# First weights of seven stages fetched by the stage ahead of each

## What was changed

The first weights of the two rotary stages, of the ternary, the scan and the causal stage are issued at the start of the refresh ahead of each. Those of the value projections are issued at the start of the rotary stages. Two semaphores that live as long as the program count the loads. The rotary weights get tiles of their own, which are now allocated over the refresh as well; the other weights lie in `qT`. Loads that came in two or more parts (ternary, scan) come in one, and the remaining loads of a stage move up in its queue.

```diff
+    def load_early(self, sp, *pairs):
+        for into, of in pairs:
+            sp.dma_start(into, of).then_inc(self.early_in, 16)
+            self.early_count += 16
+    def load_values(self, sp, into, wv):
+        for half in range(2):
+            sp.dma_start(into[:, half], self.dram[wv][half].rearrange("(c p) n -> p c n", p=P)).then_inc(self.values_in, 16)
+            self.values_count += 16
...
+        if early:
+            @block.sync
+            def _(sp):
+                net.load_early(sp, *early)
...
+Rotary = namedtuple("Rotary", "w tabs loads")
+def rotary_weights(net, tag, chunks, names, mem):
+    d = net.dram
+    w = net.sb(tag + "_w", [P, len(names), KC, chunks * P], ctx=mem)
+    tabs = net.sb(tag + "_rope", [P, 2, S], ctx=mem)
+    loads = [(w[:, n], d[name].rearrange("(c p) n -> p c n", p=P)) for n, name in enumerate(names)]
+    return Rotary(w, tabs, loads + [(tabs[:], d[tag + "_rope"])])
+def value_weights(net, F):
+    return net.qT[:].rearrange("p c n -> p (c n)")[:, 0:2 * KC * F].rearrange("p (o c n) -> p o c n", o=2, c=KC)
...
+        form = rotary_computed if len(rotary.loads) == 5 else rotary_moved
+        form(net, tag, chunks, rotary, (qT, kT), wv, HEADS // 2 * width)
+        attend_pairs(net, tag, width, chunks, extra_bias, qT, kT, ahead)
...
-            for n in range(4):
-                sp.dma_start(w[:, n], d[wts[n]].rearrange("(c p) n -> p c n", p=P)).then_inc((wq_in, wk_in)[n // 2], 16)
-            sp.dma_start(tabs[:], d[tag + "_rope"]).then_inc(tab_in, 16)
+            net.load_values(sp, value_weights(net, F), wv)
         @block.tensor
         def _(pe):
+            pe.wait_ge(net.early_in, loaded)
             for n, (t, c, h) in enumerate(UNITS):
-                if c == h == 0:
-                    pe.wait_ge((wq_in, wk_in)[t], 32)
...
-            dve.wait_ge(tab_in, 16)
+            dve.wait_ge(net.early_in, loaded)
...
-            for t in range(2):
-                sp.dma_start(w[:, t], d[wts[t]].rearrange("(c p) n -> p c n", p=P)).then_inc((wq_in, wk_in)[t], 16)
-            sp.dma_start(tabs[:], d[tag + "_rope"]).then_inc(tab_in, 16)
+            net.load_values(sp, value_weights(net, F), wv)
...
-            for half in range(2):
-                sp.dma_start(w[:, half], d[wv][half].rearrange("(c p) n -> p c n", p=P)).then_inc(w_in, 16)
...
-            pe.wait_ge(w_in, 32)
+            pe.wait_ge(net.values_in, loaded)
...
+def causal_weights(net):
+    w = held(net, 3 * KC * D).rearrange("p (m c n) -> p m c n", m=3, c=KC)
+    return Rows(w, [(w[:, n], net.dram["L3_attn_W" + x].rearrange("(c p) n -> p c n", p=P)) for n, x in enumerate("qkv")])
...
-            sp.dma_start(w[:, 1], d["L3_attn_Wk"].rearrange("(c p) n -> p c n", p=P)).then_inc(wk_in, 16)
-            sp.dma_start(w[:, 0], d["L3_attn_Wq"].rearrange("(c p) n -> p c n", p=P)).then_inc(wq_in, 16)
             sp.dma_start(cols[:, 0], d["L3_attn_bq"]).then_inc(bias_in, 16)
             sp.dma_start(cols[:, 1], d["L3_attn_bk"]).then_inc(bias_in, 16)
-            sp.dma_start(w[:, 2], d["L3_attn_Wv"].rearrange("(c p) n -> p c n", p=P)).then_inc(wv_in, 16)
...
+            pe.wait_ge(net.early_in, loaded)
             project(0)
-            pe.wait_ge(wv_in, 16)
...
+def held(net, n):
+    return net.qT[:].rearrange("p c n -> p (c n)")[:, 0:n]
+def ternary_rows(net):
+    w = held(net, 8 * D).rearrange("p (t n) -> p t n", n=D)
+    return Rows(w, [(w, net.dram["L1_ffn_w_fc"].rearrange("(t p) n -> p t n", p=P))])
...
-            for n, name in enumerate(("L1_ffn_w_fc", "L1_ffn_w_proj")):
-                rows = d[name].rearrange("(t p) n -> p t n", p=P)
-                for h in range(2):
-                    sp.dma_start(w[n][:, part(n, h)], rows[:, part(n, h)]).then_inc(w_in[n][h], 16)
-                if n == 0:
-                    sp.dma_start(v[:], d["L1_ffn_v"]).then_inc(rank_in, 16)
-                    sp.dma_start(fbT[:], d["L1_ffn_fbT"]).then_inc(rank_in, 16)
-                    sp.dma_start(uT[:], d["L1_ffn_uT"]).then_inc(rank_in, 16)
-                    sp.dma_start(gate[:], spread(d["L1_ffn_gate"], (R, 1))).then_inc(rank_in, 16)
+            sp.dma_start(v[:], d["L1_ffn_v"]).then_inc(rank_in, 16)
+            sp.dma_start(fbT[:], d["L1_ffn_fbT"]).then_inc(rank_in, 16)
+            sp.dma_start(uT[:], d["L1_ffn_uT"]).then_inc(rank_in, 16)
+            sp.dma_start(gate[:], spread(d["L1_ffn_gate"], (R, 1))).then_inc(rank_in, 16)
+            rows = d["L1_ffn_w_proj"].rearrange("(t p) n -> p t n", p=P)
+            for h in range(2):
...
-                dve.wait_ge(w_in[n][h], 16)
+                if n == 0:
+                    dve.wait_ge(net.early_in, loaded)
+                else:
+                    dve.wait_ge(pr_in[h], 16)
...
+def scan_weights(net):
+    w = held(net, KC * 6 * P).rearrange("p (c n) -> p c n", c=KC)
+    return Rows(w, [(w, net.dram["L2_attn_W_in"].rearrange("(c p) n -> p c n", p=P))])
...
-            w_rows = d["L2_attn_W_in"].rearrange("(c p) n -> p c n", p=P)
-            sp.dma_start(w[:, :, 4 * P:], w_rows[:, :, 4 * P:]).then_inc(w_in, 16)
             sp.dma_start(bcols[:], d["L2_attn_b_in"]).then_inc(tables_in, 16)
             sp.dma_start(lb[:], d["L2_attn_lb"]).then_inc(tables_in, 16)
-            sp.wait_ge(w_in, 16)
-            sp.dma_start(w[:, :, 0:4 * P], w_rows[:, :, 0:4 * P]).then_inc(w_in, 16)
         @block.tensor
         def _(pe):
+            pe.wait_ge(net.early_in, loaded)
             for n in range(12):
-                if n % 4 == 0 and n <= 4:
-                    pe.wait_ge(w_in, 16 + 4 * n)
...
-        refresh(net, "na0", add=out_of_cross)
-        self_attention(net, "a0", 16, 2, ["L0_q", "L0_qr", "L0_k", "L0_kr", "L0_v"], "alibi", ("L0_proj", "L0_proj_b"))
+        with ExitStack() as mem:
+            rotary = rotary_weights(net, "a0", 2, ["L0_q", "L0_qr", "L0_k", "L0_kr"], mem)
+            refresh(net, "na0", add=out_of_cross, early=rotary.loads)
+            self_attention(net, "a0", 16, 2, rotary, "L0_v", "alibi", ("L0_proj", "L0_proj_b"))
...
         with net.eight_chunks("act_a1"), ExitStack() as mem:
             wo = net.sb("pa1_w", [P, 8, D], ctx=mem)
-            self_attention(net, "a1", 64, 8, ["L1_q", "L1_k", "L1_v"], "band", ("L1_attn_Wo", None, wo))
-            refresh(net, "nf1", add=Add("L1_attn_Wo", None, 8, None, wo))
+            rotary = rotary_weights(net, "a1", 8, ["L1_q", "L1_k"], mem)
+            refresh(net, "na1", add=out_of_cross, early=rotary.loads)
+            self_attention(net, "a1", 64, 8, rotary, "L1_v", "band", ("L1_attn_Wo", None, wo))
+            first = ternary_rows(net)
+            refresh(net, "nf1", add=Add("L1_attn_Wo", None, 8, None, wo), early=first.loads)
         with net.eight_chunks("act_f1"), ExitStack() as mem:
             wprT = net.sb("wprT", [P, 8, D], ctx=mem)
...
-        refresh(net, "na2", add=out_of_cross)
+        first = scan_weights(net)
+        refresh(net, "na2", add=out_of_cross, early=first.loads)
...
-        refresh(net, "na3", add=out_of_cross)
-        causal_attention(net, "a3")
+        first = causal_weights(net)
+        refresh(net, "na3", add=out_of_cross, early=first.loads)
+        causal_attention(net, "a3", first)
         refresh(net, "nf3")
```

More of the change, by code:

```diff
@@ L70, in __init__ @@
         self.next_count = 0
+        self.early_in = nc.alloc_semaphore("early_in")
+        self.early_count = 0
+        self.values_in = nc.alloc_semaphore("values_in")
+        self.values_count = 0
         whole = [ctx.enter_context(nc.psum_tensor(f"banks{i}", [P, 2048], F32)) for i in range(2)]
@@ L180, with refresh @@
 Query = namedtuple("Query", "w bias mask")
-def refresh(net, tag, add=None, xn=None):
+def refresh(net, tag, add=None, xn=None, early=()):
     nc, d = net.nc, net.dram
@@ L914, in _, with self_attention, rotary_computed @@
                 cycle(k)
-def self_attention(net, tag, width, chunks, wts, extra_bias, ahead):
+Rotary = namedtuple("Rotary", "w tabs loads")
[7 more added lines that the diff above has]
+    return net.qT[:].rearrange("p c n -> p (c n)")[:, 0:2 * KC * F].rearrange("p (o c n) -> p o c n", o=2, c=KC)
+def self_attention(net, tag, width, chunks, rotary, wv, extra_bias, ahead):
     with ExitStack() as mem:
-        F = chunks * P
         qT = net.sb(tag + "_qT", [P, chunks, TOK], ctx=mem)
         kT = net.sb(tag + "_kT", [P, chunks, TOK], ctx=mem)
[L927 to L934, removed]
+        form = rotary_computed if len(rotary.loads) == 5 else rotary_moved
+        form(net, tag, chunks, rotary, (qT, kT), wv, HEADS // 2 * width)
+        attend_pairs(net, tag, width, chunks, extra_bias, qT, kT, ahead)
+def rotary_computed(net, tag, chunks, rotary, outs, wv, F):
     nc, d = net.nc, net.dram
     UNITS = [(t, c, h) for t in range(2) for c in range(chunks) for h in range(2)]
[L938 to L941, removed]
+    with ExitStack() as mem, stage(nc, "full taken rotated") as (block, full, taken, rotated):
```

(99 more changed lines are left out.)

## What the kernel has to compute

```python
x = x + _L0_xattn_ref(_layernorm(x, axis=-1), ctx_1024, ...)
x = x + _L0_attn_ref(_layernorm(x, axis=-1), ...)    # rotary, heads of 16, distance bias
x = x + _L0_ffn_ref(_layernorm(x, axis=-1), ...)
x = x + _L1_xattn_ref(_layernorm(x, axis=-1), ctx_1024, ctx_1024, ...)
x = x + _L1_attn_ref(_layernorm(x, axis=-1), ...)    # rotary, heads of 64, band mask
x = x + _L1_ffn_ref(_layernorm(x, axis=-1), ...)     # ternary weights, rounded on the chip
x = x + _L2_xattn_ref(_layernorm(x, axis=-1), ctx_1024, ctx_1024, ...)
x = x + _L2_attn_ref(_layernorm(x, axis=-1), ...)    # gated scan in both directions
x = x + _L2_ffn_ref(_layernorm(x, axis=-1), ...)
x = x + _L3_xattn_ref(_layernorm(x, axis=-1), ctx_1024, ...)
x = x + _L3_attn_ref(_layernorm(x, axis=-1), ...)    # one head, causal
x = x + _L3_ffn_ref(_layernorm(x, axis=-1), ...)
```

## The kernel as it stood

| | |
|---|---|
| time, median of three runs | 4281.98 us |
| time of the profiled execution | 4287.8 us |
| its span | 4286.0 us |
| TensorE busy in matmuls | 3780.5 us (88%) |
| VectorE / ScalarE / GpSimd busy | 2310.3 / 1775.5 / 778.6 us |
| mean rate of all DMA | 78 GB/s |
| first attention stage: ScalarE masks the queries | 767.18 to 771.07 us, one operation pair of 3.89 us |
| first attention stage: first eviction of values | at 771.27 us, after 0.20 us of waiting for TensorE |
| second refresh stage of a cross attention | about 2090.6 to 2105.4 us |
| matmuls of the first rotary stage | 733.5 to 763.8 us |
| matmuls of the second rotary stage | 2111.5 to 2169.7 us |
| loads of the second rotary stage's two 1 MB weights, issue to landing | 5.4 and 7.5 us |

### Its profile

The page is one execution under the profiler, slowest core; times in us unless marked ns, Lnnn a source line. Parts: engine busy times, 40 slices in busy tenths (PEclk is TensorE's granted clock), DMA queues, the critical chain, the costliest instruction groups (busy, mean ns, idle before and its releaser), DMA issues. The chain is left out here.

```text
span 4286.0 us, 141799 instructions
## 1 busy us (share of the span) xinstructions
PE 3780.5 (88%) x63182; PEld 2943.9 (69%) x63182; DVE 2310.3 (54%) x6110; ACT 1775.5 (41%) x3656; POOL 778.6 (18%) x509
## 2 busy tenths in 40 slices
PE   7999998669994999999877999999945699999988
PEld 5877786547772787878535678777725577877865
DVE  4555554465446566666555355555552365665642
ACT  4555553212222454545322355555522344545531
POOL 1111110016772111111000111111021211111100
PEclk9999999679996999999887999999977899999998
DMA  2111110028994112121220111111015511111201
GB/s 86 36 46 41 41 33 13 8 73 296 348 346 164 56 51 70 53 69 38 55 66 32 49 34 48 41 41 49 3 28 208 191 60 53 64 59 50 58 11 34
DMA packets 126575, 332.48 MB, mean 78 GB/s; under 512 B 34896, under 2 KB 72288, under 8 KB 122224
## 3 DMA queue, kind: packets, MB, share of 16 engines
q1 hardware_dynamic: 110272, 285.25, 20.2%
q0 software_dynamic: 12960, 35.41, 2.2%
q10 hardware_dynamic: 2736, 2.75, 0.2%
HBM read 288.00 MB, written 26.96 MB: 73 GB/s over the span
## 5 line engine op out<-in xcount | busy, mean ns | idle before, releaser
L681 DVE CUSTOM_DVE_ANT_0 banks<-banks,x_shade 128x384 f32<-128x384 f32 (+2 forms) x1024 | 558.0, 607 | 496.9 <-PE banks L536 496.9
L685 DVE TENSOR_REDUCE x_pm<-banks 128x4 f32<-128x1536 f32 (+2 forms) x256 | 467.8, 1827 | 459.2 <-PE banks L536 459.2
L854 ACT ACTIVATE x_kT<-banks,x_bk 128x384 f32<-128x384 f32 (+2 forms) x512 | 305.3, 596 | 830.1 <-PE banks L578 830.1
L565 PE MATMUL banks<-x_wh,x_ch 128*128 128x256 f32 (+1 forms) x1664 | 527.5, 317 | 8.3 <-ACT x_pl L839 1.8
L460 POOL TENSOR_TENSOR x_cl<-xnT,x_ch 128x1601 fp32r<-128x1601 f32 x60 | 218.1, 3635 | 1674.9 <-ACT x_ch L844 1674.9
L523 PE MATMUL banks<-x_q,x_kT 32*128 32x128 f32 x13312 | 475.2, 274 | 1.5 <-issue 1.4
L565 PE MATMUL banks<-x_wl,x_ch 128*128 128x256 f32 (+1 forms) x1664 | 471.5, 283 | 4.7 <-issue 4.7
L565 PE MATMUL banks<-x_wh,x_cl 128*128 128x256 f32 (+1 forms) x1664 | 473.1, 284 | 1.3 <-issue 1.3
L536 PE MATMUL banks<-x_kT,x_q 32*128 32x384 f32 (+2 forms) x4096 | 444.6, 507 | 27.5 <-DVE x_v L719 14.8
L565 PEld LDWEIGHTS banks<-x_wh,x_ch 128*128 128x128 f32 (+1 forms) x1664 | 311.4, 187 | 203.7 <-ACT x_pe L839 64.1
L523 PEld LDWEIGHTS banks<-x_q,x_kT 32*128 32x128 f32 x13312 | 430.7, 183 | 4.8 <-issue 2.2
(11 more groups left out here) (385 smaller groups left out, 6085.4 us busy)
## 6 DMA issues: line engine op xcount, KB each, us to landing
e_w<-in_L_pack SPq DMA_DIRECT2D x127, 608.0 KB, 5.8
x_raw<-in_ctxT SPq DMA_DIRECT2D x60, 800.5 KB, 5.8
xnT<-in_ctxT SPq DMA_DIRECT2D x60, 800.5 KB, 4.4
e_w<-in_L_pack SPq DMA_DIRECT2D x21, 1154.0 KB, 8.0
x_shade<-mask_rows SPq DMA_DIRECT2D x64, 192.0 KB, 3.3
e_yt<-routed_y SPq DMA_DIRECT2D x8, 1024.0 KB, 7.0
x_shade<-mask_rows SPq DMA_DIRECT2D x32, 256.0 KB, 3.2
a_swap<-a_raw SPq DMA_DIRECT2D x64, 128.0 KB, 2.3
```

What stands on the lines that cost most here:

```text
L565: last = nc.tensor.matmul(bank[0:w, (t - lo) * D:(t - lo + 1) * D], x[:, u, c, t * P:t * P + w], y[:, 1, c, :], start=(c == m == 0), stop= ...
L681: ins = nc.vector.tensor_tensor_reduce(scored_keys, scored_keys, shade[:, lo:hi], 1.0, -3.4e38, ALU.add, ALU.max, pm[:, c, j, g:g + 1])
L685: nc.vector.tensor_reduce(pm[:, c, :, g], net.quads[1 - k % 2][:, :, 0:hi - lo], AX.X, ALU.max).then_inc(max_done, 1)
L854: nc.scalar.activation(kT[:, c, lo:hi], bank[:, 0:hi - lo], ACT.Identity, bias=col[:, c:c + 1]).then_inc(k_taken, 1)
```

## Timing with the edit

New time over old: 0.9937, so faster.

| | before | after |
|---|---|---|
| time, median of 8 runs each | 4279.49 us | 4252.76 us |
| lowest and highest | 4272.48, 4292.86 | 4244.56, 4263.32 |
| span of the profiled execution | 4286.0 us | 4261.5 us |
| ratio of times, 95% interval | | 0.9937, 0.9921 to 0.9953 |

A forecast was written before the change was run, and what follows sets the result against it. Where the change acts, the kernel was taken as bound by latency, not arithmetic or bandwidth. Gains of 19.0 + 5.2 + 0.2 = 24.4 us, with two small terms nearly cancelling, gave 4257 us, range 4240 to 4275.

The forecast's parts named there:

- the ternary stage: Ternary stage's start: its 5.7 us wait for first weights goes, except 1.15 us that stays.
- the first attention stage: First attention stage's start: about 0.2 us gained, because ScalarE masks queries for 3.89 us before evicting a value.
- Five stages behind a refresh: Starts of both rotary, the ternary, scan and causal stages: first weights issued a stage earlier gain 19.0 us.
- Second attention stage: Its start: of 17.07 us TensorE idle, only the 5.24 after the issue go; the rotary stage's VectorE tail stays.
- Two small terms that would cancel: TensorE spared low-clock matmuls, perhaps 2 us gained; late biases and tables holding first evictions, perhaps 1 to 2 us lost.
- The strongest way to the other side: Second rotary swaps queue behind 1 MB of values, side tables become waits, five refreshes slow by some 2 us: 4290 us.

## Afterwards

### Why the prediction was right in its sum and wrong in two of its terms

The main cause is the landing time of a stage's first weights, taken off the path between the stage's start and its first operation. Fetching the same weights again at the stage's head made the kernel as slow as before when the first operation waited for them (ratio 1.0007) and left it fast when it didn't (0.9953). TensorE's idle time at the start of the seven stages fell from 50.6 to 25.0 us, and the time fell by 26.7 us.

The forecast was 24.4 us. By what each stage kept, its terms measured 18.1, 4.6 and 1.4 us, 24.1 in all. That the sum came so near is in part luck: one term (the ternary stage) was 0.6 us too large, one (the first attention stage) 1.2 us too small, and they offset each other.

- **Five stages behind a refresh, forecast 19.0 us by taking 1.15 us of barrier and last eviction off each wait: measured 18.1.** The waits fell by 3.44 (first rotary), 5.40 (second rotary), 3.75 (ternary), 2.77 (scan) and 2.74 us (causal). Where nothing else was waited for, 1.18 to 1.19 us stayed. Summing the waits as they stand in the view of waits would have promised 24.8 us.
- **Second attention stage, forecast 5.2 of 17.07 us: measured 4.57.** The rest of that wait is the rotary stage's tail on VectorE, and 12.50 us of it are still there. The gap tells a little less than the stage gained: TensorE was done with the rotary stage 0.7 us sooner and waited 0.6 us longer for VectorE before the first issue. From the first matmul of the rotary stage to the first of the attention stage the time fell from 75.25 to 69.96 us, by 5.3.
- **First attention stage, forecast 0.2 us: wrong, 1.4.** The step that failed was that ScalarE's masking of the queries (3.89 us) would hold the first eviction, and so the stage. It held only the first evictions, while matmuls of the values run ahead in other banks. In the timeline before,

```profile
767.15 0.88 SPq L1106 DMA_DIRECT2D qT<-in_L_v  x2
...
770.08 8.52 PE L1135 MATMUL banks<-qT,xnT 128*64 128x128 f32 x128 [6.33 <-DMA qT<-in_L_v]
...
778.97 1.08 PE L1129 MATMUL banks<-a_kT,a_qm 32*64 32x64 f32 x64 [0.37 <-ACT a_v L1250]
```

the first scores start 11.82 us after the stage's first issue, and after the change

```profile
763.07 0.34 SPq L1130 DMA_DIRECT2D a_dist<-in_a_dist  x1
...
763.10 3.90 ACT L1270 ACTIVATE a_qm<-a_qT,parity 128x2048 f32<-128x2048 f32 x2 [34.60 <-PEq L44]
763.12 10.03 PE L1158 MATMUL banks<-qT,xnT 128*64 128x128 f32 x128 [3.44 <-PEq L44]
...
773.52 0.70 PE L1152 MATMUL banks<-a_kT,a_qm 32*64 32x64 f32 x38 [0.37 <-ACT a_v L1273]
```

10.45 us after it. The first value matmul comes 2.9 us sooner, the value matmuls stretch from 8.52 to 10.03 us behind the masking, and 1.4 us of gain stay.

- **Ternary stage, forecast 4.55 us (5.7 less 1.15) from VectorE's wait for the big weights: 3.95 us, but by a mechanism that the forecast lacked.** TensorE waited there at the same time for four small tables that stood in the queue behind the big weights. From the stage's first issue to the first matmul of the hidden layer it took 17.50 us before and 13.55 after. With the big weights early and the small tables behind as many bytes as before (the run that fetched the weights again and waited for them in no operation), it took 17.36, a gain of 0.14 us, though VectorE started at once. So the term hangs on the small tables having moved to the head of the queue, which came with the change; that its size came out near the forecast is luck.
- **Two small terms that would cancel (fewer matmuls at the low clock, 1.2 GHz, gaining perhaps 2 us; side tables as the next waits, costing 1 to 2 us): neither is seen.** From first to last matmul the seven stages together took 420.9 us before and 421.9 after, within the spread of the profiles. In the causal stage both terms went another way than forecast. ScalarE's first eviction now waits 5.07 us, at the end of it for a side table, the mask. But TensorE ran its first 16 matmuls without a pause, so this wait held nothing there. These 16 took 10.02 us instead of 9.30, as more of them ran at the low clock: the granted clock was 0.50 for the first 5.9 us after, and for the first 4.3 us before.
- **The strongest way to the other side, that swaps queue behind the values and early loads slow the refreshes: it didn't happen.** In the kernel before with the value weights alone fetched early, the second rotary stage took 57.1 us (58.2 before). In the changed kernel VectorE waited 0.9 us for the swaps (0.3 before). The refresh that carries 2 MB of early loads took 14.29 us before and after, and the five refreshes with early loads together took 90.4 us before and 89.5 after. One of them, ahead of the scan stage, lasted 1.0 us longer (14.07 us for 13.10, at a granted clock of 0.86 for 0.96); TensorE's 16 matmuls just ahead of it, before the early load was issued, were slower too (3.67 us for 3.31), so the load is not shown to be the cause.

The Trainium skill, "DMA: Bandwidth & Descriptors", section "Rules for kernel authors", advises to issue a DMA early, compute, and wait on its semaphore late, so that the fixed cost overlaps. This case's trace agrees: the first matmul of the second rotary stage starts 0.05 us after the stage's first issue, where it had started 5.44 us after.

The Trainium skill, "SBUF — State Buffer", section "The DMA setup-cost knee", puts a transfer at about 2 us plus its bytes at 436 GB/s. By that a 1 MB load is an estimated 4.4 us; the second rotary stage's first 1 MB took 5.4 us from issue to landing, and the measurement decides.

### What to carry to other kernels

A wait for a load at a stage's start is worth what lies between the first issue and the first operation, not the whole idle time that the profile puts down to the load: the barrier and the stage before have their share in it. Even that is kept only as far as the next engine keeps up: the first attention stage kept 1.4 of 2.9 us. When the big load goes, look at what else the stage's queue brings and who waits for it. Here small tables behind 1 MB kept their reader waiting 4.6 us from the last one's issue, and 1.9 us at the head of the queue, and they held nearly the whole gain of their stage (3.8 of 3.95 us). To test such a move without undoing it, fetch the data a second time into memory that nothing reads, once waited for and once not.

### What the runs showed of the hardware that was not expected

A stage that the change does not touch moved by more than any of the seven terms. The second layer's cross attention, from its first to its last matmul, in the profile before, the profile after, and that of the changed kernel with the first weights fetched a second time that no operation waits for (window, its length, busy us and instructions of PE, PEld, DVE, ACT, POOL, granted clock, DMA share, GB/s):

```profile
1341.98:2086.31 744.33, 706.40 (x14752) 570.31 (x14752) 440.80 (x1565) 358.06 (x717) 108.78 (x34) 0.97 0.18 56
```

```profile
1333.60:2085.86 752.26, 712.27 (x14752) 574.02 (x14752) 441.10 (x1565) 357.15 (x716) 108.82 (x34) 0.96 0.18 55
```

```profile
1330.91:2071.51 740.60, 703.62 (x14752) 567.85 (x14752) 440.68 (x1565) 357.81 (x717) 108.74 (x34) 0.97 0.18 56
```

In all six profiles the same 14752 matmuls took 740.6 to 752.3 us. In these three, VectorE's, ScalarE's and GpSimd's busy times agree within 1 us, TensorE's differ by 8.7, and the mean granted clock is lowest in the longest. Such drifts added up, so that the span of the last of the three profiles is 31.4 us shorter than before while its seven gaps shrank by 21.9. Differences of the size of this change are therefore read from the gaps of single stages, which were 1.18 or 1.19 us in every profile wherever only the barrier and the last eviction of a refresh were waited for, and from repeated times, but not from two spans. Why the clock was lower in some executions of this stage was not tested.
